# Graph layer on one core: the narrow step as one run ahead of the wide step, and the last 16 tiles' loads held

**Trace summary.** One profiled execution on the slowest core, in us unless ns is written; L12 is line 12 of the kernel. 1 busy time (PEld: TensorE's weight loads), 2 busy tenths in 40 slices (PEclk: granted clock), 3 DMA queues, 4 the chain that ended last, 5 costly groups with the idle time before them and its releaser, 6 DMA issues.

```text
span 383.3 us, 12472 instructions
## 1 busy us (share of the span) xinstructions
PE 368.1 (96%) x5794; PEld 225.1 (59%) x5794; DVE 287.8 (75%) x341; ACT 65.4 (17%) x161; POOL 54.5 (14%) x86
## 2 busy tenths in 40 slices
PE   4997999999999999999999999999999999999993
PEld 4663456655565665556555656665565556456982
DVE  6999969992798199549917981995499279849756
ACT  5510400220050005002200400050013005001121
POOL 4756700100010001001000100010010001001055
PEclk9999999999999999999999999999999999999999
DMA  7999999992699399939965993999299669920012
GB/s 253 390 385 381 387 386 387 385 386 110 214 388 386 116 347 387 363 105 391 386 226 210 386 385 122 323 387 379 87 392 387 247 222 387 385 108 2 3 45 97
DMA packets 55747, 108.39 MB, mean 283 GB/s; under 512 B 2544, under 2 KB 3824, under 8 KB 55696
## 3 DMA queue, kind: packets, MB, share of 16 engines
q1 hardware_dynamic: 54832, 107.22, 76.8%
q10 hardware_dynamic: 736, 0.32, 0.3%
q0 software_dynamic: 128, 0.07, 0.1%
HBM read 106.29 MB, written 1.31 MB: 281 GB/s over the span
## 4 chain that ended last, share of the span: by engine, by line
PE 88%; SPq 6%; DMA 3%; DVE 1%; ACT 1%; issue 0%; DVEq 0%
PE rest_sum L706 41%; PE h_sum L737 33%; PE rest_sum L755 6%; SPq L227 5%; DMA work<-adj_dram 3%; PE h_sum L755 2%; PE rest_sum L802 2%; PE h_sum L802 2%; SPq L224 1%; PE rest_sum L813 0%; DVE xr L654 0%; DVE fin L608 0%; PE h_sum L884 0%; PE rest_sum L859 0%; DVE fin L640 0%
## 5 line engine op out<-in xcount | busy, mean ns | idle before, releaser
L490 DVE STREAM_TRANSPOSE work<-work 128x1024 f32<-128x1024 f32 x200 | 227.5, 1204 | 17.5 <-PE rest_sum L706 17.5
L706 PE MATMUL rest_sum<-work,e 128*64 128x256 f32 x1600 | 177.3, 380 | 1.8 <-DMA work<-adj_dram 1.8
L706 PEld LDWEIGHTS rest_sum<-work,e 128*64 128x64 f32 x1600 | 113.1, 137 | 67.6 <-issue 8.7
L737 PE MATMUL h_sum<-work,v_rep 32*64 32x512 f32 x2304 | 140.5, 589 | 0.6 <-ACT v_rep L384 0.6
L737 PEld LDWEIGHTS h_sum<-work,v_rep 32*64 32x64 f32 x2304 | 57.2, 132 | 44.6 <-issue 37.2
L317 POOL COPY v_rep<-v_t 32x256 f32<-32x256 f32 x36 | 14.4, 399 | 294.5 <-DVE v_t L504 264.6
L409 ACT COPY v_rep<-v_t 32x256 f32<-32x256 f32 x68 | 27.4, 404 | 159.1 <-DVE v_t L504 127.0
L529 DVE TENSOR_TENSOR h_acc<-rest_sum,h_acc 128x256 f32<-128x256 f32 x28 | 9.9, 416 | 50.4 <-PE rest_sum L755 50.4
L755 PE MATMUL rest_sum<-work,v_rep 32*64 32x256 f32 x896 | 38.7, 375 | 0.0
L755 PEld LDWEIGHTS rest_sum<-work,v_rep 32*64 32x64 f32 x896 | 21.9, 132 | 25.8 <-issue 25.2
L399 ACT COPY v_first<-rest_sum 128x256 f32<-128x256 f32 x8 | 3.0, 372 | 109.0 <-issue 108.0
(11 more groups left out here) (89 smaller groups left out, 136.0 us busy)
## 6 DMA issues: line engine op xcount, KB each, us to landing
work<-adj_dram SPq DMA_DIRECT2D x90, 1024.0 KB, 14.4
work<-adj_dram SPq DMA_DIRECT2D x20, 512.0 KB, 12.0
xr<-x_dram SPq DMA_DIRECT2D x5, 256.0 KB, 4.7
out_dram<-xr SPq DMA_DIRECT2D x8, 128.0 KB, 1.9
out_dram<-xr ACTq DMA_DIRECT2D x2, 128.0 KB, 1.8
gamma<-L_gnn_ln_gamma_dram POOLq DMA_DIRECT2D x1, 32.0 KB, 5.4
beta<-L_gnn_ln_beta_dram POOLq DMA_DIRECT2D x1, 32.0 KB, 5.5
w_two<-L_gnn_W_u_dram ACTq DMA_DIRECT2D x1, 16.0 KB, 3.3
```

The costliest lines, as they stand in the source:

```text
L490: nc.vector.transpose(pair, pair).then_inc(pair_turned, 1)
L706: last = nc.tensor.matmul(part[D * h:D * h + D], e[:, t, :], work[:, p % 2, t, W // 2 * h:W // 2 * h + W // 2], start=t in (0, 2 * split), ...
L737: last = nc.tensor.matmul(h_sum[g][D * h:D * h + D, 0:WIDE * SQ].rearrange("d (b t r) -> d b t r", b=2, r=SQ), block_of(p, g, j), wide_row ...
```

**Old kernel.**

| what | value |
|---|---|
| profiled execution | 385.09 us, its span 383.3 us |
| TensorE (PE) busy | 368.1 us, 96% of the span |
| VectorE (DVE) busy | 287.8 us, 75% |
| ScalarE (ACT) / GpSimd (POOL) busy | 65.4 us / 54.5 us |
| granted TensorE clock | 0.998 of full speed |
| queue of the big loads | 107.22 MB, 76.8% of 16 engines' span |
| rate in the slices in which it runs through | 385 to 388 GB/s in most |
| chain that ended last, by engine | PE 88%, SP's queue 6%, DMA 3% |

**Task.**

```python
h = relu(layernorm(x))
# rows 0..2047 with W_u, diag_u, par_u, the others with W_i, diag_i, par_i
u = par_u[0] * par_u[1] * (diag_u[:, None] * h_u @ W_u) + h_u
i = par_i[0] * par_i[1] * (diag_i[:, None] * h_i @ W_i) + h_i
e = concatenate([u, i])
g = adj @ (adj.T @ e)
out = x + (g - mean(g)) * rsqrt(var(g) + 1e-5) * ln_gamma + ln_beta + h
```

**Change tried.** The narrow sums of a panel are no longer placed between the blocks of the wide sums: all of them run first, and then all of the wide sums. The loads of a panel wait for the wide sums of two panels earlier. Those of tiles 24 to 39 (`HELD = 24`) wait in addition until the narrow step of the panel before is over; in the last panel they wait for nothing more.

```diff
-    EARLY = 4
+    HELD = 24
...
                     if p >= 2:
-                        sp.wait_ge(wide_done if k < 2 * WIDE // LOAD else narrow_done, p - 1)
+                        sp.wait_ge(wide_done, p - 1)
+                        if LOAD * k >= HELD:
+                            sp.wait_ge(narrow_done, p if p < PANELS - 1 else p - 1)
                     load(p, k)
...
             def narrow_step(p):
                 pe.wait_ge(pair_turned, PAIRS * p + PAIRS)
+                at_least(pe, v_pooled, G * p)
+                at_least(pe, v_ready, 2 * p)
                 for k in range(BLOCKS // 2):
                     for g in range(G):
                         last = narrow_sums(p, g, k)
                 last.then_inc(narrow_done, 1)
 
-
-            def both_steps(p):
-                pe.wait_ge(pair_turned, PAIRS * p + PAIRS)
+            def wide_step(p):
+                pe.wait_ge(pair_turned, PAIRS * p + WIDE)
                 pe.wait_ge(v_pooled, G * p)
                 pe.wait_ge(v_ready, 2 * p)
                 if p == 1:
                     pe.wait_ge(narrow_taken, G)
                 for j in range(BLOCKS):
                     for g in range(G):
                         last = wide_sums(p, g, j, j == 0, j == BLOCKS - 1)
-                    if EARLY <= j < EARLY + BLOCKS // 2:
-                        for g in range(G):
-                            rest = narrow_sums(p, g, j - EARLY)
-                    if j == EARLY + BLOCKS // 2 - 1:
-                        rest.then_inc(narrow_done, 1)
                 last.then_inc(wide_done, 1)
...
             for p in range(2, PANELS):
                 add_pairs(p, 0, WIDE_AT, WIDE_AT)
                 if p < last_p:
-                    both_steps(p - 1)
-                else:
-                    wide_step(p - 1)
+                    narrow_step(p - 1)
+                wide_step(p - 1)
                 add_pairs(p, WIDE_AT, PAIRS, WIDE_AT)
             pe.wait_ge(wide_taken, 2 * G)
             narrow_step(last_p - 1)
```

**Effect.** Run time went down by 0.61%.

The kernel after takes 383.07 us (median of 6 runs, 382.48 to 383.22), the one before 384.89 us in the same comparison; the ratio is 0.9939 with a 95% interval of 0.9923 to 0.9955. That is 1.8 us faster, outside the range that was given, 383.6 to 385.8 us.

The account below looks back on a forecast made before the run. The prediction took TensorE's matmul streaming to bound the kernel. Seven steps of 17.4 to 17.6 us would add 0 to +1.3 us, nearer 0, with about 0.3 us counted back from longer steps: 384.7 us, range 383.6 to 385.8.

Parts of the forecast that it names:

- Only TensorE's streaming or a new wait of TensorE can move the time: From 38 to 372 us the chain is TensorE's matmuls; only slower or faster streaming or its own wait changes the time.
- The step in plain order takes 17.4 to 17.6 us: Narrow run then wide run, against 17.37 us interleaved; over seven steps 0 to +1.3 us, nearer 0.
- The held loads land in time: Loads held until about 119.5 us take 10.9 us, landing by about 131 us; additions reading tile 16 start about 133.3 us.
- Some steps are longer than 17.37 us: Interleaved steps such as the one at 185.71 us, 18.28 us long; plain order might recover losses, counted as about 0.3 us.
- The strongest way to the other side: Narrow-to-wide change and waits before the wide run cost 0.19 us or more at all seven steps: 386.2 us; slower's chance 0.19.

**Why the prediction was wrong.**

**The main cause.** The kernel became 1.8 us faster because TensorE no longer runs out of its own instructions. In the kernel before, four of the seven steps (the narrow and wide sums between two panels' additions) were longer than 17.37 us, by 1.88 us together, and in the two longest TensorE's weight loads halted for 0.86 us at 198.19 us and for 0.60 us at 232.59 us, with no engine or semaphore to wait for. In the kernel after, all seven take 17.37 us and no halt is left.

TensorE's instructions come by DMA, 45 packets of 16 KB for 11,588 instructions, and 46 when 128 more instructions were put ahead. Number the packets from 0, and count from 256 times that number: at the first halt the packet started only when TensorE was 364 instructions past this mark; TensorE stopped at 450 and went on 1.2 us after the packet's end. So it is in all fourteen halts of more than 0.5 us that five kernels show: each stands 449 or 450 past the mark of a packet, and ends 1.2 to 1.5 us after that packet's end.

By this count, how much of a delay TensorE can bear depends on how fast it uses instructions: 18 per us in the additions (320 in 17.42 us), where the packets of the long additions start at 207 to 217 past the mark under load and none halts; 50 per us in the interleaved sums (64 in 1.29 us); 70 per us in a narrow run (256 in 3.64 us). With the loads of tiles 24 to 39 cut to a sixteenth, and nothing else changed, the kernel before took 383.33 us and its steps 17.37 us each, and packets that had started under loads of over 380 GB/s started 1.6 to 2.8 us earlier.

**It is the hold that mends it, and the order that makes the hold affordable.** The plain order without the hold took 389.86 us, 4.7 us more than the kernel before, with 385 to 388 GB/s of loads through each narrow run and halts of up to 2.05 us behind it. With the hold, the narrow runs see 5 to 84 GB/s, no packet starts later than 322 instructions past its mark (418 without the hold), and no halt is left. In the interleaved order with the narrow blocks from the first wide block on, a hold of tiles 28 to 39 took the loss of the steps from 2.9 to 0.6 us, but the narrow sums ended only some 10 us into the step, the held tiles came late for the additions, which cost 4.9 us, and the kernel took 388.44 us, where without the hold it took 386.29. A narrow run that is over in 3.6 us is what lets the hold end in time: behind it the additions kept their 17.42 us.

Point by point:

- *Only TensorE's streaming or a new wait of TensorE can move the time.* Right that it is TensorE; but what moved the time was a wait that TensorE already had, for its own instructions, and that went away.
- *The step in plain order takes 17.4 to 17.6 us, with the change from 128-row to 32-row matmuls paid once.* Right, at its lower end: 3.64 + 13.73 = 17.37 us, where a wide run that follows the additions takes 13.92 us.
- *The held loads land in time, so TensorE waits for none.* Right: the additions behind the steps still take 17.42 us each. But from this the hold was taken to be neutral; its effect on the instruction packets, the other DMA traffic at that time, was not looked for.
- *Some steps are longer than 17.37 us, 18.28 us in one; "a microsecond or two could come back; the rows don't show what they hang on, so I count little of it, about 0.3 us".* This is the step that failed: the way of the gain was named, but priced at 0.3 us, and put down to the order if to anything. All 1.88 us came back, and not by the order, which alone took 4.7 us more than the kernel before. The loss was read from the chain, but not followed to its halts, where the weight loads' idle time was marked "issue" and a packet of the instruction queue stood beside it.
- *The strongest way to the other side, 0.19 us or more at each step for changing shapes.* It didn't occur: the steps in the plain order are no longer than the best interleaved ones.

What stays open: when a block is asked for isn't in the trace, only when its packet starts, and neither is which instructions a packet carries. One reading of the fixed place is that a new block begins there, and that its packet starts about when TensorE begins on the block ahead of it: with the loads cut, packets start in the steps 170 to 231 past the mark, some 220 to 280 instructions before the place of the halts. No run shows it outright. That the delay is a wait behind the packets of the loads is inferred from the loads' rate at that time and from its absence when the loads were held or cut; and the hold alone with the order exactly as before (narrow blocks from the fifth wide block on) was not tried.

**What to carry to other kernels.**

When an engine that sets the end issues many short instructions, look in its timeline for idle time marked "issue" in the middle of an even stretch, and count whether the halts stand at the same remainder of 256 and end a fixed time after a packet of the instruction queue: then it is the instruction stream that is late. Whether bulk transfers delay it, as here, is seen by cutting them. Put the densest instructions where the DMA engines can be left alone, and hold loads that aren't due, as long as the hold is shorter than the loads' own slack (here 3.6 us was, 10 us was not). Ahead of a change to the order of loads, ask what else uses the same DMA engines.

**What the runs showed of the hardware.**

Bulk loads at 387 GB/s left TensorE's matmuls at their full rate (a narrow run took 3.64 us at 387 GB/s and at 63 GB/s alike) and yet cost up to 2.1 us a step through its instructions. In fourteen halts TensorE stopped 449 or 450 instructions past 256 times the number of the late packet (counted from 0), and went on 1.2 to 1.5 us after that packet's end (197.82 to 199.05 us before, 227.22 to 228.76 us with the narrow run first and nothing held). A halt of the weight loads isn't all lost: with 128 instructions put ahead, one of 0.68 us left its step at 17.37 us.
